# Five graph layers on one core: weight preparation moved among the first steps, three orders instead of one, heads turned by DMA

### Which function is being tuned?

```python
Q = x @ Wq; K = x @ Wk; V = x @ Wv                      # layers 0 and 4
w = softmax(where(adj == 0, -inf, Q @ K.T * scale)); x = layer_norm(x + (w @ V) @ Wo + bo)

q, k, v = (x @ W + b, split into 8 heads of 32)         # layer 1
attn = softmax(where(adj == 0, -inf, q @ k.T * scale))  # (8, 256, 256) per graph
x = layer_norm(x + (attn @ v, heads joined) @ Wo + bo)

for k in range(2):                                      # layers 2 and 3
    attn = softmax(where(adj == 0, -1e10, q @ kk.T / sqrt(128))) ; x = layer_norm(x + (attn @ x) @ Wc[k].T)
```

### What does the change do?

Weight preparation becomes 13 steps that stand in a table of their own for the first half turn, between the steps of the first two graphs; each consumer waits for its own weights. The first, the middle and the last half turns get separate tables, and all tables are new: the heads of a young graph now end within its young half turn. For the heads, TensorE's second, transposed score product and ScalarE's shift are gone. ScalarE takes both exponentials from the one score product, with queries on the partitions; GpSimd takes the difference; then one transposing DMA per head and graph moves the high and low fp16 parts (256 KB) from `p16` to `p16_t`, and the product with v reads `p16_t`. That is 256 transposing DMAs on the queue that also carries the loads and the stack transfers. head_output moves to the graph's second bank, and the score bank is released by the exponentials instead of by head_output. The diff, cut to its core (the remaining tables are of the same kind):

```diff
+PREP = ["qk_0", "vo_0", "q1", "k1", "v1", "o1", "qk_4", "vo_4", "last", "qk2", "c2", "qk3", "c3"]
+SOURCE = {"qk_0": ("q0T", "k0T"), "vo_0": ("v0T", "o0"), "qk_4": ("q3T", "k3T"), "vo_4": ("v3T", "o3"), "o1": (), "last": ()}
+TILE = {"qk_0": (0, 1), "vo_0": (2, 3), "q1": (0,), "k1": (1,), "v1": (2,), "o1": (), "qk_4": (0, 3), "vo_4": (1, 2),
+        "last": (), "qk2": (0,), "c2": (3,), "qk3": (1,), "c3": (2,)}
+PREP_BANK = {"qk_0": 0, "vo_0": 1, "q1": 2, "k1": 3, "v1": 0, "o1": 1, "qk_4": 2, "vo_4": 3, "last": 0, "qk2": 1, "c2": 2,
...
+FIRST_ORDERS = {
+    "PE": steps_of("""
+y0 prep 0, y1 turn 0, y0 turn 0, y0 prep 1, y0 project 0, y0 prep 2, y0 values 0, y1 project 0, y0 score 0
+y0 prep 3, y1 values 0, y0 probs 0, y1 score 0, y0 attend 0, y1 probs 0, y1 attend 0, y0 turn 1, y0 prep 4
...
 ORDERS = {
-y0 turn 0, o0 head_output 5, o1 head_output 4, y1 turn 0, o1 head_exp 5, o1 head_score 7, o0 head_exp 7
-o0 head_output 6, o1 head_exp 6, y0 values 0, o1 head_output 5, o0 head_output 7, o1 head_exp 7
...
+y0 turn 0, y1 turn 0, o1 probs 1, o0 probs 1, o1 attend 1, o0 attend 1, y0 project 0, y0 values 0, y1 project 0
+y0 score 0, y1 values 0, o0 turn 2, y1 score 0, y0 probs 0, o0 project 2, o1 turn 2, y0 attend 0, o0 values 2
...
+y1 load 0, y0 stack 0, y1 stack 0, y0 stack 1, y1 stack 1, y0 flip 0, y0 stack 2, y1 flip 0, y1 stack 2
+y1 flip 1, y0 flip 1, y0 flip 2, y1 flip 2, y0 stack 3, y1 flip 3, y0 flip 3, y1 stack 3, y1 flip 4, y0 flip 4
+y1 flip 5, y0 flip 5, y0 load 0, y1 flip 6, y0 flip 6, y1 flip 7, y0 flip 7, o0 store 0, o1 store 0
...
+LAST_ORDERS = {
+    "PE": steps_of("""
+o1 probs 1, o0 probs 1, o0 attend 1, o1 attend 1, o0 turn 2, o0 project 2, o1 turn 2, o0 values 2, o0 score 2
...
-def all_turns(engine, turns, steps, order):
-    half_turn(order, steps, (0, 0), None)
+def all_turns(engine, turns, steps, first, order, last):
+    half_turn(first, steps, (0, 0), None)
     with engine.Fori(0, turns - 1) as i:
         half_turn(order, steps, (1, i), (0, i))
         half_turn(order, steps, (0, i + 1), (1, i))
     half_turn(order, steps, (1, turns - 1), (0, turns - 1))
-    half_turn(order, steps, None, (1, turns - 1))
+    half_turn(last, steps, None, (1, turns - 1))
...
+        p16 = per_seat("p16", [2, C, 2, N], F16)
+        p16_t = per_seat("p16_t", [2, C, 2, C, P], F16)
+        p32 = [[prob[s], xt[s]] for s in range(SLOTS)]
...
-            for n in range(STAGED):
-                if n >= 4:
-                    sp.wait_ge(raw_split, n - 3)
...
+            def prep(s, i, n):
+                name = PREP[n]
+                for raw, t in zip(SOURCE.get(name, (name,)), TILE[name]):
+                    if last_user(TILE, n, t):
+                        sp.wait_ge(prep_done, last_user(TILE, n, t))
+                    sp.dma_start(tile[t][:, :, :], weights[RAW.index(raw)].rearrange("(c p) n -> p c n", p=P)).then_inc(tile_in[t], 16)
...
+            def flip(s, i, r):
+                u = use(s, i)
+                sp.wait_ge(head_lo[s], u * HEADS + r + 1)
+                sp.sem_inc(flip_asked, 1)
+                sp.dma_start_transpose(p16_t[s][:, r % 2].rearrange("p c l k q -> p (c l k) q"),
+                                       p16[s][:, r % 2].rearrange("p c l n -> p (c l n)")).then_inc(flipped[s][r % 2], 16)
...
+                if is_first(s, i):
+                    pe.wait_ge(prep_done, {0: PREP.index("qk_0") + 1, 1: PREP.index("k1") + 1}.get(l, len(PREP)))
...
-                if r == 1 or r == 2:
-                    pe.wait_ge(head_maxed[s], u * HEADS + r)
-                if r >= 3:
-                    pe.wait_ge(head_read[s], u * HEADS + r - 2)
+                if r >= 1:
+                    pe.wait_ge(head_exp[s], u * HEADS + r)
...
-            def head_exp_t(s, i, r):
-
-                u, dst, q = use(s, i), two(s, 1), r // 2
-                pe.wait_ge(shift_made[s], u * HEADS + r + 1)
-                if r == 0:
-                    pe.wait_ge(rest_made[s], u + 1)
-                else:
-                    pe.wait_ge(head_exp[s], u * HEADS + r)
-                for k in range(C):
-                    kk = slice(k * P, (k + 1) * P)
-                    pe.matmul(dst[:, k, :], stack[s][:, q % 2, 1, r % 2, kk], stack[s][:, q % 2, 0, r % 2, :],
-                              start=(k == 0), stop=False)
-                for k in range(C):
-                    kk = slice(k * P, (k + 1) * P)
-                    for c in range(C):
-                        mm = pe.matmul(dst[:, k, c * P:(c + 1) * P], shifted[s][:, r % 2, c, kk], identb[:, :],
-                                       start=False, stop=(k == C - 1 and c == C - 1))
-                mm.then_inc(scored_t[s], 1)
...
-                pe.wait_ge(head_lo[s], u * HEADS + r + 1)
+                pe.wait_ge(flipped[s][r % 2], u * 64 + 16 * (r // 2) + 16)
...
-                        pe.matmul(dst[:, c, :], ht_hi[s][:, r % 2, k, q], right, start=(k == 0), stop=False)
-                        mm = pe.matmul(dst[:, c, HD + 1:], ht_lo[s][:, r % 2, k, q], right[:, HD + 1:],
+                        pe.matmul(dst[:, c, :], p16_t[s][:, r % 2, c, 0, k, :], right, start=(k == 0), stop=False)
+                        mm = pe.matmul(dst[:, c, HD + 1:], p16_t[s][:, r % 2, c, 1, k, :], right[:, HD + 1:],
...
-            def shift(s, i, r):
+            def head_exp_of(s, i, r):
                 u = use(s, i)
                 act.wait_ge(head_maxed[s], u * HEADS + r + 1)
-                if r >= 2:
-                    act.wait_ge(scored_t[s], FIRST + u * HEADS + r - 1)
-                for c in range(C):
-                    a = act.activation(shifted[s][:, r % 2, c, :], mask[s][:, c, :], ACT.Identity,
-                                       bias=head_max[s][:, r, c:c + 1])
-                a.then_inc(shift_made[s], 1)
-
-            def head_exp_t(s, i, r):
-                u = use(s, i)
-                act.wait_ge(scored_t[s], FIRST + u * HEADS + r + 1)
+                if r == 1:
+                    act.wait_ge(vc_made[s], 2 * u + 2)
                 if r >= 2:
                     act.wait_ge(head_lo[s], u * HEADS + r - 1)
-                    act.wait_ge(head_done[s], u * HEADS + r - 1)
-                act.activation(ht_hi[s][:, r % 2], two(s, 1), ACT.Exp)
-                act.activation(ht[s][r % 2][:, :, :], two(s, 1), ACT.Exp).then_inc(head_exp[s], 1)
+                    act.wait_ge(flipped[s][r % 2], u * 64 + 16 * (r // 2))
+                for c in range(C):
+                    act.activation(p16[s][:, r % 2, c, 0, :], two(s, 0)[:, c, :], ACT.Exp, bias=head_max[s][:, r, c:c + 1])
+                for c in range(C):
+                    a = act.activation(p32[s][r % 2][:, c, :], two(s, 0)[:, c, :], ACT.Exp, bias=head_max[s][:, r, c:c + 1])
+                a.then_inc(head_exp[s], 1)
...
-            act.wait_ge(weights_ready, 1)
...
+            def prep(s, i, n):
+                name = PREP[n]
+                b = prep_bank[PREP_BANK[name]]
+                dve.wait_ge(prep_product, n + 1)
+                if name in ("qk_0", "vo_0", "qk_4", "vo_4"):
+                    split_product(name, b[:, :].rearrange("p (c n) -> p c n", c=C))
...
-                pool.tensor_tensor(ht_lo[s][:, r % 2], ht[s][r % 2][:, :, :], ht_hi[s][:, r % 2],
+                pool.tensor_tensor(p16[s][:, r % 2, :, 1, :], p32[s][r % 2][:, :, :], p16[s][:, r % 2, :, 0, :],
```

More of the change, by code:

```diff
@@ new lines @@
+"""),
+    "DVE": steps_of("""
+y0 values 0, y1 mask 0, y0 prep 0, y0 turn 0, y0 mask 0, y1 turn 0, y0 prep 1, y0 project 0, y0 prep 2
+y1 project 0, y0 score 0, y0 split 0, y0 prep 3, y0 probs 0, y0 inverse 0, y1 score 0, y1 split 0, y0 attend 0
+y0 stats 0, y0 mean 0, y1 probs 0, y0 norm 0, y1 inverse 0, y1 attend 0, y0 turn 1, y1 stats 0, y1 mean 0
+y1 norm 0, y0 project 1, y1 values 0, y1 turn 1, y0 prep 4, y1 project 1, y0 head_score 0, y0 values 1
+y1 values 1, y0 prep 5, y0 head_score 1, y1 head_score 0, y0 prep 6, y0 head_score 2, y1 head_score 1, y0 prep 7
@@ new lines @@
+y1 head_output 7, y0 head_output 7, y0 probs 1
+"""),
+    "ACT": steps_of("""
+y0 turn 0, y1 turn 0, y0 project 0, y1 project 0, y0 values 0, y0 score 0, y1 values 0, y0 probs 0, y1 score 0
+y1 probs 0, y0 turn 1, y0 project 1, y1 turn 1, y1 project 1, y0 values 1, y0 head_exp 0, y1 values 1
+y0 head_exp 1, y1 head_exp 0, y1 head_exp 1, y0 head_exp 2, y1 head_exp 2, y0 head_exp 3, y1 head_exp 3
+y1 head_exp 4, y0 head_exp 4, y1 head_exp 5, y0 head_exp 5, y1 head_exp 6, y0 head_exp 6, y1 head_exp 7
@@ new lines @@
+y0 head_output 4, y1 head_output 4, y1 head_exp 6, y0 head_exp 6, y0 head_output 5, y1 head_output 5
+y1 residual 1, y1 head_exp 7, y0 head_exp 7, y0 values 2, y1 head_output 6, y0 values 3, y1 head_output 7
+y0 head_output 6, y0 head_output 7, y0 mean 1, y0 ready 0, y1 mean 1, y0 values 4
+"""),
+    "SP": steps_of("""
+y0 prep 0, y1 first_load 0, y0 first_load 0, y0 prep 1, y0 prep 2, y0 load 0, y0 prep 3, y0 prep 4, y0 prep 5
```

(206 more changed lines are left out.)

225 lines of the change are left out of this document (104 added, 121 removed).

### What did one profiled run look like?

One profiled execution on the slowest core, in us unless ns is written; L12 is line 12 of the kernel. 1 busy time (PEld: TensorE's weight loads), 2 busy tenths in 40 slices (PEclk: granted clock), 3 DMA queues, 4 the chain that ended last, 5 costly groups with the idle time before them and its releaser, 6 DMA issues.

```text
span 1612.7 us, 36999 instructions
## 1 busy us (share of the span) xinstructions
PE 1493.7 (93%) x12857; PEld 1400.7 (87%) x13024; DVE 1298.9 (81%) x3283; ACT 998.2 (62%) x2369; POOL 963.4 (60%) x935
## 2 busy tenths in 40 slices
PE   6689999899998999899998999989998999999875
PEld 5579989898998989899898989989898998989865
DVE  4558888788988888798887889878887888888855
ACT  0285857567584766748575684847667585765832
POOL 0174757567575666657665665756665586666643
PEclk7899999999999999999999999999999999999987
DMA  5142214031320413123040312204031230403100
GB/s 159 34 112 68 65 35 111 15 93 41 85 61 28 110 30 86 42 77 69 30 116 9 99 41 77 69 28 106 21 99 42 57 89 28 105 21 73 41 14 13
DMA packets 69540, 100.79 MB, mean 62 GB/s; under 512 B 10336, under 2 KB 40672, under 8 KB 69344
## 3 DMA queue, kind: packets, MB, share of 16 engines
q1 hardware_dynamic: 69344, 98.23, 24.1%
HBM read 22.69 MB, written 8.39 MB: 19 GB/s over the span
## 4 chain that ended last, share of the span: by engine, by line
PE 72%; DVE 16%; issue 6%; POOL 2%; ACT 2%; SPq 1%; DMA 1%; DVEq 0%; POOLq 0%; ACTq 0%
PE bank L397 16%; PE bank L398 14%; PE bank L399 14%; PE bank L433 4%; PE bank L470 4%; PE bank L512 3%; PE bank L484 3%; PE bank L526 2%; DVE stats L835 2%; PE bank L531 2%; PE bank L549 2%; DVE bank L827 2%; PE bank L510 2%; DVE y L852 2%; DVE head_out L865 1%
## 5 line engine op out<-in xcount | busy, mean ns | idle before, releaser
L958 POOL TENSOR_TENSOR rstd<-var_eps,half 128x2 f32<-128x2 f32 x160 | 111.8, 698 | 361.5 <-DVE var_eps L846 358.6
L617 ACT ACTIVATE shifted<-mask,head_max 128x256 bf16<-128x256 bf16 x512 | 231.2, 514 | 43.5 <-DVE head_max L859 43.5
L952 POOL TENSOR_TENSOR ht_lo<-prob,ht_hi 128x512 f16<-128x512 f32 x128 | 149.5, 1174 | 129.4 <-ACT prob L628 129.4
L917 POOL TENSOR_TENSOR xres<-xres,row_b 128x512 f32<-128x512 f32 x160 | 205.8, 1286 | 12.5
L915 POOL TENSOR_TENSOR xres<-y,row_g 128x512 f32<-128x512 f32 x160 | 205.4, 1284 | 4.9 <-POOL xres L909 3.5
L859 DVE TENSOR_REDUCE head_max<-bank 128x2 f32<-128x512 f32 x256 | 172.0, 682 | 32.8 <-PE bank L512 32.5
L627 ACT ACTIVATE ht_hi<-bank 128x512 f16<-128x512 f32 x256 | 153.1, 598 | 67.1 <-PE bank L531 66.2
L602 ACT ACTIVATE prob<-bank,neg_max 128x256 f32<-128x256 f32 x256 | 118.7, 471 | 105.4 <-DVE neg_max L789 105.4
L852 DVE TENSOR_SCALAR y<-bank,mean_var,rstd 128x256 f32<-128x256 f32 x320 | 155.8, 537 | 22.8 <-POOL rstd L958 22.5
L563 ACT ACTIVATE xt_hi<-bank 128x512 fp32r<-128x512 f32 x160 | 94.0, 598 | 124.2 <-PE bank L433 112.9
L397 PE MATMUL bank<-v,xt_hi 128*128 128x256 f32 x512 | 154.3, 301 | 13.1 <-DVE xt_lo L803 13.1
(11 more groups left out here) (162 smaller groups left out, 5309.0 us busy)
## 6 DMA issues: line engine op xcount, KB each, us to landing
stack<-parts SPq DMA_DIRECT2D x512, 128.0 KB, 2.3
xin<-in_x SPq DMA_DIRECT2D x32, 256.0 KB, 2.8
adj_sb<-in_adj SPq DMA_DIRECT2D x32, 256.0 KB, 2.9
out<-xres SPq DMA_DIRECT2D x32, 256.0 KB, 2.2
xt<-in_weights SPq DMA_DIRECT2D x15, 256.0 KB, 2.8
row_g<-in_rows SPq DMA_DIRECT2D x5, 128.0 KB, 3.1
row_b<-in_rows SPq DMA_DIRECT2D x5, 128.0 KB, 3.1
o<-in_weights SPq DMA_DIRECT2D x1, 256.0 KB, 4.4
```

The lines of the kernel that those rows point to most:

```text
L617: a = act.activation(shifted[s][:, r % 2, c, :], mask[s][:, c, :], ACT.Identity, bias=head_max[s][:, r, c:c + 1])
L917: pool.tensor_tensor(xres[s][:, :, :], xres[s][:, :, :], wide(f"b{l - 1}"), ALU.add).then_inc(res_made[s], 1)
L952: pool.tensor_tensor(ht_lo[s][:, r % 2], ht[s][r % 2][:, :, :], ht_hi[s][:, r % 2], ALU.subtract).then_inc(head_lo[s], 1)
```

### How long did it take before?

| what | value |
|---|---|
| time, median of 3 runs | 1614.67 us (1611.27 to 1615.34) |
| the profiled execution's own time | 1614.51 us |
| its span in the profile | 1612.7 us |
| PE (TensorE matmul) busy | 1493.7 us, 93% |
| DVE (VectorE) busy | 1298.9 us, 81% |
| ACT (ScalarE) busy | 998.2 us, 62% |
| POOL (GpSimd) busy | 963.4 us, 60% |
| mean granted TensorE clock | 0.972 of full speed |
| chain that ended last | PE 72%, DVE 16%, issue 6% |

### Did it help?

Faster: a run takes 4.4% less time than it did.

The kernel takes 1542.92 us (1539.1 to 1546.02), against 1614.54 us: a ratio of 0.956 (0.953 to 0.959), 72 us saved of the 115 us forecast, and inside the forecast's range.

The account below looks back on a forecast made before the run. TensorE was taken as the mid-run limit (191.8 of 200 us busy), VectorE close behind (170.7), neither at the start. 1615 - 85 (middle) - 30 (start) = 1500 us, 8 in 10 between 1435 and 1610.

Parts of the forecast that it names:

- 85 us in the middle: Mid-run: one transposed score product less per head saves TensorE 136 us (0.53 us each, 8 heads, 32 graphs); 85 counted.
- a VectorE nearly as full: Mid-run: VectorE keeps 170.7 us busy in 200 against TensorE's about 175, so both will not run without gaps.
- The transposing DMAs overlap with the old graphs' work: DMA queue: 16 transposing DMAs, at plain transfers' 2.3 and 2.8 us, fit into a half turn of about 90 us.
- Slower if each held the queue for 7 us or more: DMA queue: 16 take 112 us, longer than the half turn before; kernel about 1850 us; slower by over 0.3%: 0.18.
- 30 us at the start: Start: preparing weights among the first steps fills idle time before the first graph's first matmul at 48 us; 30 counted.

### Why was the forecast right in direction and too large?

The kernel was forecast at 1500 us and measured at 1542.9, inside the range of 1435 to 1610. The measured gain, 72 us, has two main causes. The removed TensorE work is the larger one: with 0.46 us of TensorE work per head put back in place of the 0.53 removed, the changed kernel takes 1583.7 us, 40.8 more. Preparing weights among the first steps is the other: moved back ahead of them, it costs 31.8 us. What held the gain down is the one queue that issues the DMAs: without the transposing DMAs the kernel takes 1498.0 us, 45 less than the 1542.9 measured.

A half turn, below, is one pass of the engines through their tables of steps; 14 lie between the start of the second and that of the sixteenth. A stack transfer is one of the 32 DMAs of a half turn that bring q and k of the heads into the layout that the score product reads.

**85 us in the middle, from the removed transposed product: the size was about right, and half of it was given back.** Without the transposing DMAs a half turn falls from 94.2 to 88.0 us, 6.1 before rounding, or 86 us over the fourteen; in the changed kernel they became 3.1 us shorter, 44 us in all. Putting 7.4 us of TensorE work a half turn back into the kernel without transposing DMAs brings 5.2 of the 6.1 us back. So about 70% of TensorE's work counted, where the forecast had counted 85 of 136 us, 63%. The reason that it gave, a VectorE nearly as full, was not tested, and the share had no working behind it: that 1498.0 us without the transposing DMAs so nearly meets the 1500 forecast is in part luck.

**The transposing DMAs overlap with the old graphs' work: this step failed.** The forecast priced them by landing (plain ones took 2.3 to 2.8 us, and 3.3 us were measured) and asked whether 16 fit into a half turn of 90 us. They do fit. But the time that counts is the issue on the queue, 1.3 us for one, behind 32 stack transfers of 0.64 us each, and a half turn has all of them in the 50 us in which its heads run: 45 of those 50 us are issues. Head scores wait for their stack transfer: between 200 and 1400 us TensorE waited 21.7 us for these and 27.9 us for transposing DMAs, and without the latter 0.6 us in all. The runs part this from the other possible costs. With the transposing DMAs issued but their result unread, the time stays at 1546.6 us, so the product's wait for the landing is not the cost. With the stack transfers merged from four to one, same bytes, and the transposing DMAs left as they are, it falls to 1502.1 us, so their traffic is not. With three transfers of 512 bytes in place of each, which hold the queue 8.4 us longer in a half turn, it rises to 1638.1 us, so slots without traffic are enough.

**Slower if each held the queue for 7 us or more: the right place to look, with the wrong bound.** It was judged against the whole half turn, as if a queue cost nothing until it is full for all of it. At 1.3 us, a fifth of that, it already cost 45 us, since it was full in one stage.

**30 us at the start: the size was right, the place was not.** Interleaving is worth 31.8 us; the 30 of 48 us had no working behind them either. But the second half turn begins only 9.1 us earlier, because the first has become longer: with the preparation moved ahead of it, it takes 90.2 us (41.9 to 132.1), against 62.2 before (48.0 to 110.2). Some 8 of these 28 us are work that stood in the second: a graph's heads now all end in its own half turn, where before only 9 of the first 16 head outputs were done at 110.2 us and the last ended at 118.4. Some 6 more are the transposing DMAs (the first half turn takes 92.4 us with them in the changed kernel, 86.6 without). What the rest is stays open. At the end the earlier heads pay back: from the last new graph's start to the last head output it was 103.7 us and is 87.9, and from there both kernels need 80 us more. Of these 15.7 us, 3.1 are those of an ordinary half turn. The forecast counted neither the longer first half turn nor the shorter end; together start and end gave 24.8 us (9.1 and 15.7).

**Not parted:** the tables are new as well, and no run here has the old tables without the second product. ScalarE's shift is gone and the score bank comes free earlier, and no run puts these back. The 0.9 us of a half turn that the returned work did not bring back may be theirs or the difference between 0.46 and 0.53 us of work per head.

### What carries over to other kernels?

Price a new DMA in a chain of many by the time that its issue holds the queue, add up all issues of that queue in the stage in which they fall, and compare with that stage, not with the period. Merging the other transfers on that queue then pays nearly like making the new ones free: 1502.1 us with four merged into one (which here brings the wrong rows, and so prices the slots alone), 1498.0 us without the new DMAs. A saving on the busiest engine counts only as far down as the next limit: 7.4 us of TensorE work a half turn were worth 5.2 us without the transposing DMAs and 2.2 with them. To find that limit, put the work back with the suspect taken out and left in, and see whether both end at the same time, as here at 93.3 us a half turn.
